# Routed experts in units of 256 rows, with weights split once and kept in DRAM as halves

## The chip, the cores and the metric

The kernel runs on one core of a Trainium2 chip. The metric is the device time of one execution in microseconds. Matrix work is done by TensorE (PE; the loading of its stationary operand is PEld), elementwise work by VectorE (DVE), ScalarE (ACT) and GpSimd (POOL); SyncE (SP) issues most transfers. Each engine runs its own list of instructions in order and waits on semaphores for the others.

## What is computed

The residual `x` is [4, 512, 512] in f32. Eight blocks are added to it one after the other; the change lies in the first three.

```python
x = x + _L0_xattn_ref(ctx_512, _layernorm(x), W, b)      # 0.6 * sigmoid(si + sj + b) + 0.4 * layernorm(x)
x = x + _L0_ffn_ref(_layernorm(x), gate_w, wg, wu, wd, sg, su, sd)
x = x + _L1_xattn_ref(ctx_512, _layernorm(x), Wq, Wk, gamma_raw)
... # five more blocks

def _L0_ffn_ref(h, ...):          # 2048 rows of 512, 32 experts of width 192, 6 of them for each row
    topk_w, topk_i = top_k(sigmoid(h @ gate_w), 6)       # weights normalised, combined below
    routed = sum over the 6: topk_w * (silu(h @ wg[e]) * (h @ wu[e])) @ wd[e]
    return routed + (silu(h @ sg) * (h @ su)) @ sd       # shared expert of width 384

# in _L1_xattn_ref: sim is [4, 512, 512]
threshold = top_k(sim, 153)[0][:, :, -1:]
A_learned = sigmoid(sim) * (sim >= threshold)            # then symmetrised and scaled
```

## The kernel before

The residual stays in SBUF as `xres`. The program is a sequence of stages, each with a barrier behind it.

**Setup** (from L242) loads the inputs and makes the projections of the similarity (`proj_hi`, `proj_lo`). **L0** (from L378) runs once for each of the four batches in a hardware loop: first sum, layernorm, the rows `h` stored in DRAM as f32 (`h_rows`), f32 transposes of them into `hT_hi` and `hT_lo` (an f16 high half and the f16 remainder), and router logits. **Routing** (from L460) picks 6 experts for each row and gives each of the 12,288 choices a slot: the slots are divided into `UNITS` = 56 units of 512 rows, each of one expert. There are 12,288 / 512 = 24 units of work and up to 32 more because each expert begins a unit of its own; unused rows have an index out of range, and their transfers are skipped.

**Shared expert** (from L781): 8 groups `m` (4 batches by 2 halves of the width). Its two weight sets are loaded and split here too. POOL writes the slot table to DRAM with 96 small indirect transfers (L795) and reads it back (L799). DVE also searches 2 of the 16 similarity tiles.

**Routed experts** (from L1008): for each unit, SP loads the expert's f32 weights (`load`, 5 transfers, 1.31 MB, into one buffer pair `wup_f`, `wdn_f`). ACT makes the f16 high halves (`split_hi`, L666 to L670) and DVE the low ones (`split_lo`, L681). POOL gathers 4 tiles of 128 rows (`gather`, an index copy L981 and an indirect transfer L984 for each) and scatters 4 (`scatter`, L996). PE turns the rows with 16 f32 transposes (L869) through one PSUM bank `pS`, ACT and DVE copy them out as halves (L911, L916), and PE does 36 matmuls of 512 columns up (`up_columns`: L124, L125, L126, three products for each pair of halves) and 20 down (`down_tile`, L698 to L702). ACT and DVE make the product of silu and up (L714, L720, L722; L729, L732, L737, L739), ACT empties the result (L941). Beside this DVE searches the 153rd largest value of a similarity tile: 20 rounds of MAX8 (L760, the 8 largest) and MATCH_REPLACE8 (L763, strike them out), 5 rounds per unit, one tile per 4 units; `take_similarity` (L750) and `keep` (L770, L773) stand around it.

The order on each engine is written by hand (`pe_step`, `act_step`, `dve_step`): at unit u PE does the up of u + 1 with the transposes of u + 2 between its thirds, then the down of u. DVE's own list is this:

```python
                if ahead == 2:
                    tokens_lo(dve, u + 2, j + 2, 0)
                    split_lo(dve, (j + 2) % 4, u + 4)
```

**The rest** (L1 feed-forward, L2, L3) follows and is not touched.

Of the kernel before, what the change touches and what calls it, by code (L numbers as in the profile page):

```python
# [31 lines left out]
UNITS = 56  # L32
ROWS_T = UNITS * S // P
# [95 lines left out]
def program(nc, x, ctx_512, mask_SxS2_bk1, mask_BxS2_bf0, L0_xattn_W, L0_xattn_b, L0_ffn_gate_w, L0_ffn_wg,  # L129
# [10 lines left out]
    with ExitStack() as whole:  # L140
# [50 lines left out]
        hT_hi = sbe("hT_hi", [P, KC, B * S], F16)  # L191
        hT_lo = sbe("hT_lo", [P, KC, B * S], F16)
# [5 lines left out]
        h_rows = nc.dram_tensor("h_rows", (NT * P, D), F32).ap()  # L198
        table_d = nc.dram_tensor("slot_table", (P * ROWS_T, 2), I32).ap()
        choice_rows = nc.dram_tensor("choice_rows", (NT * P * TOPK, D), F32).ap()  # L200

        first = whole.enter_context(ExitStack())
        def sbe(name, shape, dt=F32):
            return first.enter_context(nc.sbuf_tensor(name, shape, dt))

        ctxs = sbe("ctxs", [P, NT, C])
        ctxT = sbe("ctxT", [P, B * S])
        proj_f = [sbe(f"proj_f{i}", [P, S]) for i in range(2)]
        w0 = sbe("w0", [P, 2])
        b0 = sbe("b0", [P, 1])  # L210
        wj_rep = sbe("wj_rep", [P, P])
        row_term = sbe("row_term", [P, NT])
        proj_w = sbe("proj_w", [P, 4, C])
        proj_wT = sbe("proj_wT", [P, 4, C])
        proj_b = sbe("proj_b", [P, 2])
        gate_f = sbe("gate_f", [P, KC, E])
        gate_hi = sbe("gate_hi", [P, KC, E], F16)
        gate_lo = sbe("gate_lo", [P, KC, E], F16)
# [12 lines left out]
        proj_done = sem("proj_done")  # L231
# [8 lines left out]
        proj_lo_done = sem("proj_lo_done")  # L240

        with ExitStack() as scope, nc.Block() as block:  # L242
# [6 lines left out]
            def _(sp):  # L249
# [11 lines left out]
                sp.dma_start(gam[:, 0:1], L1_xattn_gamma_raw.rearrange("(a c) -> a c", a=1).to_broadcast([P, 1])).then_inc(gamma_in, 16)  # L261
                for b in range(B):
# [15 lines left out]
            def _(pe):  # L278
# [19 lines left out]
                for i in range(4):  # L298
                    for b in range(B):
                        if n >= 2:  # L300
                            pe.wait_ge(proj_done, n - 1)
# [5 lines left out]
            def _(act):  # L307
# [8 lines left out]
                for i in range(4):  # L316
                    for b in range(B):
                        act.wait_ge(proj_ready, n + 1)
                        if n >= 2:
                            act.wait_ge(proj_lo_done, n - 1)  # L320
                        act.activation(proj_f[n % 2][:], pP[n % 2][:], ACT.Identity,
                                       bias=0.0 if i < 2 else proj_b[:, i - 2:i - 1]).then_inc(proj_done, 1)
                        act.wait_ge(proj_done, n + 1)
                        act.activation(proj_hi[i][:, b * S:(b + 1) * S], proj_f[n % 2][:], ACT.Copy)\
                            .then_inc(proj_hi_done, 1)
                        n += 1

            @block.vector
            def _(dve):
# [13 lines left out]
                for i in range(4):  # L343
                    for b in range(B):
                        dve.wait_ge(proj_hi_done, n + 1)
                        dve.tensor_tensor(proj_lo[i][:, b * S:(b + 1) * S], proj_f[n % 2][:],
                                          proj_hi[i][:, b * S:(b + 1) * S], ALU.subtract).then_inc(proj_lo_done, 1)
                        n += 1

# [5 lines left out]
        l0_norm_done = sem("l0_norm_done")  # L355
        x1_done = sem("x1_done")
        h_done = sem("h_done")
        hT_ready = sem("hT_ready")
# [6 lines left out]
        with ExitStack() as scope:  # L365
# [4 lines left out]
            sig = sbl("sig", [P, TPB, S])  # L370
            xn = sbl("xn", [P, TPB, D])
            h = xn
# [3 lines left out]
            pH = psum_banks(scope, "l0hT", KC)  # L376
            pL = psum_banks(scope, "l0log", 1)[0]
            with nc.Fori(0, B) as b, nc.Block() as block:  # L378
                @block.tensor
                def _(pe):  # L380

                    pe.matmul(pC[:], wj_rep[:], ctxT[:, bass.ds(b * S, S)], start=True, stop=True)\
                        .then_inc(col_ready, 1)
# [2064 lines left out]
```

## Time and profile before

| | |
|---|---|
| median of 3 runs | 2886.48 us (2886.05 to 2887.76) |
| the profiled execution | 2886.99 us |
| its span in the profile | 2885.2 us |
| mean granted clock of TensorE | 0.756 |
| PE / DVE / ACT / POOL busy over the span | 67% / 74% / 46% / 26% |
| routed experts, from 340 to 1339.3 us | 999.3 us |

The span runs from the first to the last recorded instruction. An engine's busy share says how much of a stretch it worked; the granted clock is the share of the full 2.4 GHz that PE was given.

### The profile page before, as it was taken

To read this page: it belongs to the slowest core of one execution; us is meant where nothing else is said; L and a number is where in the kernel's file an instruction comes from. 1 tells how busy PE (TensorE), PEld (TensorE's weight loads), DVE (VectorE), ACT (ScalarE), POOL (GpSimd) and SP (SyncE) were. 2 spreads that over 40 slices of the span, in tenths; PEclk is the share of its full clock that TensorE was granted. 3 is DMA by queue.
4 is the path that set the end of the run, shared out by engine and by line. 5 is a ranking of instruction groups with operands and counts; after the bars stand their busy time and mean duration, and the time that the engine had idled before them with its cause. 6 is when DMAs were issued, how large, how long until landed. Compare 5 with 4: busy or idle time off the path is not lost. (4 is left out here: it accounts for less than half of the span.)

```text
span 2885.2 us, 42087 instructions
## 1 busy us (share of the span) xinstructions
PE 1938.4 (67%) x13980; PEld 918.3 (32%) x13988; DVE 2145.7 (74%) x3558; ACT 1317.2 (46%) x1840; POOL 752.8 (26%) x922
## 2 busy tenths in 40 slices
PE   5328689999999999993003342877645686868856
PEld 3213234444444444441002220112421343435523
DVE  4668679999998999896756653113859999999965
ACT  3202145655565556561001110102767777777664
POOL 0027545555555555552410001000100000000000
PEclk7559889999999999997556666888865555555578
DMA  2110146555554232224730004000031010000001
GB/s 92 44 40 1 44 145 184 166 166 171 173 162 131 74 90 73 73 73 158 265 124 0 0 0 169 0 0 0 15 160 45 2 46 2 2 2 2 3 15 44
DMA packets 152473, 213.17 MB, mean 74 GB/s; under 512 B 34242, under 2 KB 111938, under 8 KB 148128
## 3 DMA queue, kind: packets, MB, share of 16 engines
q1 hardware_dynamic: 96484, 152.34, 16.0%
q0 software_dynamic: 38976, 50.83, 6.2%
q10 hardware_dynamic: 16896, 8.39, 1.1%
q8 instruction: 80, 1.31, 0.2%
q14 instruction: 37, 0.30, 0.0%
HBM read 201.46 MB, written 76.87 MB: 96 GB/s over the span
## 5 line engine op out<-in xcount | busy, mean ns | idle before, releaser
L124 PE MATMUL moeU<-hT_hi,wup_hi 128*128 128x512 f16 x768 | 296.6, 386 | 64.0 <-DVE wdn_lo L681 53.5
L126 PE MATMUL moeU<-hT_hi,wup_lo 128*128 128x512 f16 x768 | 295.6, 385 | 0.0
L984 POOL DMA_INDIRECT hT_lo<-h_rows,gather_at x224 | 241.9, 1080 | 202.4 <-POOL gather_at L981 162.9
L2172 DVE TENSOR_TENSOR probs_lo<-probs 128x2048 f16<-128x2048 f32 x128 | 285.0, 2284 | 10.3 <-ACT probs L2111 10.3
L996 POOL DMA_INDIRECT choice_rows<-hT_lo,scatter_at x224 | 240.4, 1073 | 192.5 <-ACT hT_lo L941 130.4
L911 ACT ACTIVATE hT_hi<-moeS 128x512 f16<-128x512 f32 x224 | 133.6, 597 | 337.4 <-PE moeS L869 335.6
L2111 ACT ACTIVATE probs<-pX 128x1024 f32<-128x1024 f32 x256 | 251.2, 1023 | 74.3 <-PE pX L2052 57.3
L125 PE MATMUL moeU<-hT_hi,wup_hi 128*128 128x512 f16 x672 | 257.5, 383 | 0.0
L760 DVE MAX8 sim_top<-dn_t 128x8 f32<-128x512 f32 x320 | 220.3, 688 | 21.8
L869 PE MATMUL moeS<-ident,hT_lo 128*128 128x128 f32 x896 | 165.0, 308 | 94.4 <-DVE hT_hi L916 75.9
L2101 ACT ACTIVATE s<-pX 128x1024 f16<-128x1024 f32 x192 | 183.7, 1021 | 69.2 <-PE pX L2032 68.4
L763 DVE MATCH_REPLACE8 dn_t<-sim_top,dn_t 128x512 f32<-128x512 f32 x304 | 205.7, 677 | 1.6 <-issue 1.2
L124 PEld LDWEIGHTS pX<-values_hi,probs 128*128 128x128 bf16 x2048 | 167.3, 104 | 121.3 <-DVE probs_lo L2172 102.1
L124 PE MATMUL pX<-values_hi,probs 128*128 128x17 f16 x2048 | 179.1, 177 | 21.8 <-DVE probs_lo L2172 21.8
L869 PEld LDWEIGHTS moeS<-ident,hT_lo 128*128 128x128 f32 x896 | 130.4, 209 | 172.3 <-DVE hT_hi L916 105.3
L916 DVE TENSOR_TENSOR hT_hi<-moeS,hT_hi 128x512 f16<-128x512 f32 x224 | 154.4, 689 | 37.4 <-ACT hT_hi L911 28.8
L125 PE MATMUL pX<-values_lo,probs 128*128 128x17 f16 x2048 | 176.3, 175 | 0.0
L126 PE MATMUL pX<-values_hi,probs_lo 128*128 128x17 f16 x2048 | 176.1, 175 | 0.0
L125 PEld LDWEIGHTS pX<-values_lo,probs 128*128 128x128 bf16 x2048 | 168.7, 105 | 0.0
L126 PEld LDWEIGHTS pX<-values_hi,probs_lo 128*128 128x128 f16 x2048 | 167.2, 104 | 0.0
L941 ACT ACTIVATE hT_lo<-moeY 128x512 f32<-128x512 f32 x224 | 128.5, 595 | 70.9 <-PE moeY L702 57.3
L2227 POOL MEMSET minus_magic<- 128x1 f32 x1 | 0.1, 99 | 604.4 <-POOLq L1957 604.4
(386 smaller groups left out, 4372.0 us busy)
## 6 DMA issues: line engine op xcount, KB each, us to landing
choice<-choice_rows SPq DMA_DIRECT2D x16, 1536.0 KB, 8.6
wup_f<-in_L_ffn_wg_dram SPq DMA_DIRECT2D x56, 384.0 KB
wup_f<-in_L_ffn_wu_dram SPq DMA_DIRECT2D x56, 384.0 KB
wdn_f<-in_L_ffn_wd_dram SPq DMA_DIRECT2D x56, 256.0 KB
wdn_f<-in_L_ffn_wd_dram SPq DMA_DIRECT2D x112, 128.0 KB
factor<-in_L_ffn_factors_dram ACTq DMA_DIRECT2D x32, 256.0 KB, 9.0
d_w<-in_L_ffn_d_w_dram SPq DMA_DIRECT2D x2, 4096.0 KB
qT_spill<-qT_stage SPq DMA_DIRECT2D x3, 2048.0 KB, 6.3
```

Of the source, the lines that this page charges most:

```text
L124: pe.matmul(out, lhs_hi, rhs_hi, start=first, stop=False)
L125: pe.matmul(out, lhs_hi, rhs_lo, start=False, stop=False)
L126: return pe.matmul(out, lhs_lo, rhs_hi, start=False, stop=last)
L760: dve.max(sim_top[:], src).then_inc(sel_step, 1)
L763: dve.match_replace(sim_work, sim_top[:], src, NEG).then_inc(sel_step, 1)
L869: mm = pe.transpose(pS[:, c * P:(c + 1) * P], rows[:, t, c::KC], ident[:])
L916: dve.tensor_tensor(tokens_of(1, j, t), pS[:].rearrange("p (c s) -> p c s", c=KC), tokens_of(0, j, t), ALU.subtract).then_inc(xT_lo_done, 1)
L984: pool.indirect_dma_start(out=rows[:, t, :], out_offset=None, in_=h_rows, in_offset=bass.IndirectOffsetOnAxis(ap=gather_at[:, t, 0:1], axi ...
L996: pool.indirect_dma_start(out=choice_rows, out_offset=bass.IndirectOffsetOnAxis(ap=scatter_at[:, t, 1:2], axis=0), in_=out_rows[:, t, :], ...
L2101: act.activation(s16[j % 2][:, 2 * i:2 * i + 2, :], pX[i][:], ACT.Copy).then_inc(s16_done, 1)
L2111: act.activation(probs[(2 * j + odd) % 4][:, 2 * half:2 * half + 2, :], pX[n % 3][:], ACT.Exp, scale=DH ** -0.5).then_inc(exp_done, 1)
L2172: dve.tensor_tensor(probs_lo[h % 3][:], probs[h % 4][:], probs_top[h % 4], ALU.subtract)\
```

## The change

**Units.** T = 256 rows, 80 of them (48 units of work and 32 more). The loop body holds 10 units (`STEPS`); all 16 similarity tiles are searched here, 5 units for each (`PER_TILE`), 4 rounds per unit.

**Weights.** The 32 experts' weights and the two sets of the shared expert are loaded and split once, in 34 jobs that lie in the earlier stages: 3 in setup, 12 in L0, 3 beside routing, 16 beside the shared expert. A job is `load_raw` (SP, 1.31 MB), `pack_hi` (ACT), `pack_lo` (DVE) and `store_packed` (SP, 1.31 MB to DRAM as halves), with two buffers for each step. In the expert stage SP brings one unit's halves in one transfer of 1.31 MB into a ring of 5.

**Rows.** `h_rows` holds both halves in f16, so PE's transposes are f16 and what comes out needs no second subtraction: ACT copies 8 x 128 columns at once. Rows, results and products have two buffers. L0 is unrolled and its batches overlap.

**Stages.** Routing and the shared expert are one block; the shared stage has no search.

```diff
-UNITS = 56
-ROWS_T = UNITS * S // P
+T = 256
+TT = T // P
+UNITS = 80
+ROWS_T = UNITS * T // P
+RING = 5
+RAW = KC * 2 * F + 2 * D
+PACKED = 2 * KC * 3 * P + 4 * D
...
+        h_rows = nc.dram_tensor("h_rows", (NT * P, 2 * D), F16).ap()
...
+        def load_raw(sp, n):
+            if n >= JOBS:
+                return
+            if n >= 2:
+                sp.wait_ge(pack_lo_done, 5 * (n - 1))
...
+        def store_packed(sp, n):
+            if is_shared(n):
+                return
+            e = expert_of(n)
+            sp.wait_ge(pack_lo_done, 5 * n + 5)
+            sp.dma_start(packed_d[e], packed_into(n)).then_inc(packed[e % 2], 16)
+
+        def pack_hi(act, n):
+
+            act.wait_ge(raw_in[n % 2], 80 * (n // 2) + 80)
+            if not is_shared(n) and expert_of(n) >= 2:
+                act.wait_ge(packed[expert_of(n) % 2], 16 * (expert_of(n) // 2))
+            f, h16 = raw_up(n), up_part(packed_into(n), 0)
+            act.activation(h16[:, :, 0:P], f[:, :, 0, 0:P], ACT.Copy, scale=W_SCALE).then_inc(pack_hi_done, 1)
+            act.activation(h16[:, :, P:2 * P], f[:, :, 1, 0:P], ACT.Copy, scale=W_SCALE).then_inc(pack_hi_done, 1)
+            act.activation(h16[:, :, 2 * P:3 * P].rearrange("p c (g f) -> p c g f", g=2), f[:, :, :, P:F],
+                           ACT.Copy, scale=W_SCALE).then_inc(pack_hi_done, 1)
+            act.activation(down_part(packed_into(n), 0), raw_down(n), ACT.Copy, scale=W_SCALE).then_inc(pack_hi_done, 1)
+
...
+                for n in range(SETUP_JOBS):
+                    load_raw(sp, n + 2)
+                    store_packed(sp, n)
...
+                act.wait_ge(x_in, 16 * B)
+                pack_hi(act, l0_job(0, 0))
+                opened(0)
+                for b in range(B):
+                    rows(b)
+                    pack_hi(act, l0_job(b, 1))
+                    if b + 1 < B:
+                        opened(b + 1)
+                    for i in range(2):
+                        act.wait_ge(hT_ready, 4 * b + i + 1)
+                        act.activation(hT_hi[:, 2 * i:2 * i + 2, b * S:(b + 1) * S],
+                                       pH[i][:].rearrange("p (c s) -> p c s", c=2), ACT.Copy).then_inc(hT_hi_done, 1)
+                    pack_hi(act, l0_job(b, 2))
                     act.wait_ge(logits_ready, b + 1)
...
+                for b in range(B):
+                    for i in range(3):
+                        load_raw(sp, l0_job(b, i) + 2)
+                        store_packed(sp, l0_job(b, i))
+                        if i == 0:
+                            sp.wait_ge(h_hi_done, TPB * b + TPB)
+                            sp.wait_ge(h_lo_done, TPB * b + TPB)
+                            sp.dma_start(h_rows.rearrange("(t p) w -> p t w", p=P)[:, b * TPB:(b + 1) * TPB, :], halves)\
+                                .then_inc(h_stored, 16)
...
+                pool.wait_ge(table_filled, 16)
+                pool.wait_ge(placed, 1)
+                for t in range(NT):
+                    for k in range(TOPK):
+                        pool.indirect_dma_start(out=table_d, out_offset=bass.IndirectOffsetOnAxis(
+                            ap=place[:, t, k:k + 1], axis=0), in_=pairs[:, t, k, :], in_offset=None)\
+                            .then_inc(table_written, 16)
...
+                for n in range(FIRST_SHARED, JOBS):
+                    load_raw(sp, n + 2)
+                    store_packed(sp, n)
...
+                        if not isinstance(it, int) or u >= RING:
+                            sp.wait_ge(moe_down_ready, TT * u - TT * (RING - 1))
+                        sp.dma_start(weights[j % RING][:], packed_d[bass.ds(e, 1)].rearrange("a p w -> (a p) w"))\
+                            .then_inc(w_in[j % RING], 16)
...
+                def gather(it, u, j, first=False):
+                    par = j % 2
+                    if not first:
+                        hold(pool, xT_ready, TT * u - TT)
+                    pool.tensor_copy(gather_at[:, par, :, :], table[:, bass.ds(TT * u, TT), :]).then_inc(gather_index, 1)
+                    hold(pool, gather_index, u + 1)
+                    for t in range(TT):
+                        pool.indirect_dma_start(out=rows[par][:, t, :], out_offset=None, in_=h_rows,
+                                                in_offset=bass.IndirectOffsetOnAxis(ap=gather_at[:, par, t, 0:1], axis=0),
+                                                bounds_check=NT * P - 1, oob_is_err=False).then_inc(gathered[par][t], 16)
...
+                def turn(it, u, j, t):
+                    pe.wait_ge(gathered[j % 2][t], 16 * nth(it, j, 2) + 16)
+                    if not isinstance(it, int) or u >= 1:
+                        pe.wait_ge(tokens_done, TT * u - TT + t + 1)
+                    for half in range(2):
+                        for c in range(KC):
+                            at = (half * KC + c) * P
+                            mm = pe.transpose(pT[t][:, at:at + P], rows[j % 2][:, t, half * D + c:(half + 1) * D:KC],
+                                              ident_h[:])
+                    mm.then_inc(xT_ready, 1)
+
...
+                            if i < TT and left >= 2:
+                                turn(it, u + 2, j + 2, i)
+                        if left >= 1:
+                            up(it, u + 1, j + 1, midway)
+                        down(it, u, j)
+                        if j % PER_TILE == PER_TILE - 2 and left >= PER_TILE:
+                            similarity(tile_at(it, j) + 1)
...
+                        tile = tile_at(it, j)
+                        part = j % PER_TILE
+                        if part == 0:
+                            take_similarity(tile)
+                        search(tile, 4 * part, min(4 * part + 2, ROUNDS + 1))
+                        if left >= 1:
+                            products(it, u + 1, j + 1)
+                        search(tile, min(4 * part + 2, ROUNDS + 1), min(4 * part + 4, ROUNDS + 1))
+                        if part == PER_TILE - 1:
+                            keep(tile)
```

DVE in the routed experts of before, the first half of one step (names: `moeS` the turned rows in PSUM, `dn_t` the similarity being searched):

```order
L916 TENSOR_TENSOR hT_hi<-moeS,hT_hi 128x4x128
L681 SCALAR_TENSOR_TENSOR wup_lo<-wup_f,wup_hi 128x4x128 x2
L681 SCALAR_TENSOR_TENSOR wup_lo<-wup_f,wup_hi 128x4x64 x2
L681 SCALAR_TENSOR_TENSOR wdn_lo<-wdn_f,wdn_hi 128x1024
L916 TENSOR_TENSOR hT_hi<-moeS,hT_hi 128x4x128
L760 MAX sim_top<-dn_t 128x8
L763 MATCH_REPLACE dn_t<-sim_top,dn_t 128x512
L916 TENSOR_TENSOR hT_hi<-moeS,hT_hi 128x4x128
L760 MAX sim_top<-dn_t 128x8
L763 MATCH_REPLACE dn_t<-sim_top,dn_t 128x512
L729 SCALAR_TENSOR_TENSOR prod_a<-moeU,silu_a 128x512
L732 SCALAR_TENSOR_TENSOR prod_c<-moeU,silu_c 64x512
```

One more L916, three rounds of L760 and L763, L737 and L739 end that step. DVE in the routed experts of the change, from the second round of a unit to its third:

```order
L1216 MAX sim_top<-dn_t 128x8
L1219 MATCH_REPLACE dn_t<-sim_top,dn_t 128x512
L1192 SCALAR_TENSOR_TENSOR moe_prod_a<-moeU,moe_silu_a 128x256
L1195 SCALAR_TENSOR_TENSOR moe_prod_c<-moeU,moe_silu_c 64x256
L1198 TENSOR_TENSOR moe_acta_lo<-moe_prod_a,moe_acta_hi 128x256
L1201 TENSOR_TENSOR moe_actc<-moe_prod_c,moe_actc 64x256
L1216 MAX sim_top<-dn_t 128x8
L1219 MATCH_REPLACE dn_t<-sim_top,dn_t 128x512
```

The split of weights (L681) and the second copy of the turned rows (L916) are gone from DVE; the two parts of the product follow each other directly and are half as wide, and a unit has two rounds of the search ahead of them and two behind them.

DVE in the shared stage of the change, one group `m` (names: `learned` and `pack_odd` hold raw and packed weights):

```order
L900 SCALAR_TENSOR_TENSOR prod_a<-sharedU,silu_a 128x512
L903 SCALAR_TENSOR_TENSOR prod_c<-sharedU,silu_c 64x512
L906 TENSOR_TENSOR acta_lo<-prod_a,acta_hi 128x512
L908 TENSOR_TENSOR actc<-prod_c,actc 64x512
L297 SCALAR_TENSOR_TENSOR learned<-learned 128x4x128 x2
L297 SCALAR_TENSOR_TENSOR learned<-learned 128x4x64 x2
L297 SCALAR_TENSOR_TENSOR learned<-learned 128x1024
L297 SCALAR_TENSOR_TENSOR pack_odd<-learned,pack_odd 128x4x128 x2
L297 SCALAR_TENSOR_TENSOR pack_odd<-learned,pack_odd 128x4x64 x2
L297 SCALAR_TENSOR_TENSOR pack_odd<-learned,pack_odd 128x1024
L892 SCALAR_TENSOR_TENSOR xres<-sharedY,xres 128x512 x4
```

Two packing jobs have the place that rounds of the search (L760, L763) had in a group of before.

## Rows read from the trace of the kernel before

**Rows 1.** Stages: us, busy (x instructions) of each engine, granted clock, DMA share, GB/s.
```profile
0.00:42.60 42.60, 28.24 (x84) 14.26 (x84) 12.61 (x22) 22.99 (x39) 1.67 (x12) 0.91 0.41 131
42.60:148.80 106.20, 38.89 (x264) 27.59 (x264) 62.79 (x152) 20.36 (x36) 8.10 (x8) 0.53 0.11 40
148.80:194.50 45.70, 3.78 (x4) 1.18 (x4) 42.82 (x126) 0.00 (x0) 1.46 (x6) 0.54 0.01 5
194.50:340.00 145.50, 112.69 (x454) 42.99 (x454) 106.66 (x196) 32.99 (x49) 97.23 (x97) 0.89 0.09 21
340.00:1339.30 999.30, 889.40 (x4074) 411.42 (x4074) 869.87 (x1582) 563.33 (x952) 560.69 (x729) 0.97 0.43 124
1339.30:2885.20 1545.90, 865.43 (x9100) 420.85 (x9108) 1050.95 (x1480) 677.48 (x764) 83.71 (x70) 0.62 0.13 49
```

**Rows 2.** Groups by form, 400 to 1290 us: busy, mean ns, idle before, releaser.
```profile
L984 POOL DMA_INDIRECT hT_lo<-h_rows,gather_at x209 | 226.1, 1082 | 188.8 <-POOL gather_at L981 150.6 <-PE moeS L869 34.8 <-issue 3.5
...
L760 DVE MAX8 sim_top<-dn_t 128x8 f32<-128x512 f32 x262 | 180.2, 688 | 15.3
L763 DVE MATCH_REPLACE8 dn_t<-sim_top,dn_t 128x512 f32<-128x512 f32 x248 | 167.8, 676 | 0.7 <-issue 0.3
L869 PE MATMUL moeS<-ident,hT_lo 128*128 128x128 f32 x832 | 151.2, 304 | 68.9 <-DVE hT_hi L916 64.6 <-ACT dn_t L746 4.2
L916 DVE TENSOR_TENSOR hT_hi<-moeS,hT_hi 128x512 f16<-128x512 f32 x209 | 144.1, 689 | 10.8 <-DVE dn_t L750 4.7 <-ACT hT_hi L911 2.5
...
L681 DVE SCALAR_TENSOR_TENSOR wup_lo<-wup_f,wup_hi 128x256 f16<-128x256 f32 x104 | 39.1, 417 | 0.0
```

**Rows 3.** Timeline of DVE in one step: start us, us, instruction.
```profile
602.76 0.68 DVE L763 MATCH_REPLACE8 dn_t<-sim_top,dn_t 128x512 f32<-128x512 f32 x1
603.35 0.68 DVE L729 SCALAR_TENSOR_TENSOR prod_a<-moeU,silu_a 128x512 f32<-128x512 f32 x1
...
605.40 0.68 DVE L760 MAX8 sim_top<-dn_t 128x8 f32<-128x512 f32 x1
...
606.31 0.68 DVE L763 MATCH_REPLACE8 dn_t<-sim_top,dn_t 128x512 f32<-128x512 f32 x1
607.14 0.69 DVE L760 MAX8 sim_top<-dn_t 128x8 f32<-128x512 f32 x1
```

**Rows 4.** Timeline of PE, small matmuls (2700 us).
```profile
2700.06 0.17 PE L126 MATMUL pX<-values_hi,probs_lo 128*128 128x17 f16 x1
2700.09 0.17 PE L124 MATMUL pX<-values_hi,probs 128*128 128x17 f16 x1
```

**Rows 5.** Timeline of PE, 16-bit transposes (2786 us).
```profile
2787.58 0.66 PE L2261 MATMUL ffnH<-ident_b,hq 128*128 128x128 bf16 x8
```

**Rows 6.** Group of ACT, 2600 to 2885 us, by form.
```profile
L2325 ACT ACTIVATE hqT<-ffnH 128x1024 bf16<-128x1024 bf16 x16 | 16.3, 1019 | 25.4 <-PE ffnH L2261 25.4
```

**Rows 7.** DMA, 400 to 900 us: queue share, and us to landing.
```profile
q1 hardware_dynamic: 39550, 38.18, 25.5%
...
hT_lo<-h_rows,gather_at POOLq DMA_INDIRECT x117, 3.6
```

**Rows 8.** Timeline around the first weight split (194 to 208 us).
```profile
194.55 0.66 SPq L656 DMA_DIRECT2D wup_f<-in_L_ffn_sg_dram  x1
...
202.28 0.63 ACT L666 ACTIVATE wup_hi<-wup_f 128x512 f16<-128x512 f32 x1 [53.65 <-DMA wdn_f<-in_L_ffn_sd_dram]
...
204.92 1.96 DVE L681 SCALAR_TENSOR_TENSOR wup_lo<-wup_f,wup_hi 128x512 f16<-128x512 f32 x4 [10.76 <-ACT wdn_hi L670]
...
206.80 1.22 DVE L681 SCALAR_TENSOR_TENSOR wdn_lo<-wdn_f,wdn_hi 128x1024 f16<-128x1024 f32 x1
```

**Rows 9.** Timeline of POOL: first table write, table read back.
```profile
195.33 1.20 POOL L795 DMA_INDIRECT slot_table<-pairs,place  x1 [44.70 <-POOLq L460]
...
322.33 0.60 POOL L799 DMA_DIRECT2D table<-slot_table  x1 [1.42 <-DMA slot_table<-pairs,place]
```

**Rows 10.** One window of 8 us in the shared stage (columns as Rows 1).
```profile
248.00:256.00 8.00, 3.89 (x10) 1.41 (x11) 7.44 (x15) 1.26 (x2) 6.17 (x7) 0.65 0.03 3
```

More of the change, by code:

```diff
@@ new lines, in sbt, with up_part @@
+        def sbt(name, shape, dt=F32):
+            return turned_scope.enter_context(nc.sbuf_tensor(name, shape, dt))
+        hT_hi = sbt("hT_hi", [P, KC, B * S], F16)
+        hT_lo = sbt("hT_lo", [P, KC, B * S], F16)
+        pack_odd = sbt("pack_odd", [P, PACKED], F16)
+        flat = learned[:].rearrange("p t s -> p (t s)")
+        raw = [flat[:, i * RAW:(i + 1) * RAW] for i in range(2)]
+        pack = [flat[:, 2 * RAW:3 * RAW].bitcast(F16), pack_odd[:]]
+        def up_part(w, half):
+            return w[:, half * KC * 3 * P:(half + 1) * KC * 3 * P].rearrange("p (c f) -> p c f", c=KC)
@@ L375, in program @@
             pC = psum_banks(scope, "l0col", 1)[0]
[L376 removed]
+            pH = psum_banks(scope, "l0hT", KC, F16)
             pL = psum_banks(scope, "l0log", 1)[0]
[L378 to L383, printed above, removed]
[L384 to L389 removed]
+            @block.tensor
@@ L594, in program @@
+                add(SHARED - 1)
+        turned_scope.close()
+        w_in = [sem(f"w_in{i}") for i in range(RING)]
+        moe_up_ready = sem("moe_up_ready")
+        moe_silu_done = sem("moe_silu_done")
+        moe_act_done = sem("moe_act_done")
+        moe_act_hi_done = sem("moe_act_hi_done")
+        moe_act_lo_done = sem("moe_act_lo_done")
+        moe_down_ready = sem("moe_down_ready")
+        evicted = sem("evicted")
         sim_ready = sem("sim_ready")
@@ L629, in program @@
[L629 to L634 removed]
+            weights = [sbl(f"weights{i}", [P, PACKED], F16) for i in range(RING)]
+            rows = [sbl(f"rows{i}", [P, TT, 2 * D], F16) for i in range(2)]
+            xT = [sbl(f"xT{i}", [P, 2 * KC, T], F16) for i in range(2)]
@@ L976, in gather @@
-            def gather(pool, u, first=False):
-                for t in range(TPB):
-                    if not first:
-                        hold(pool, xT_ready, TPB * u - TPB + t + 1)
-                    pool.tensor_copy(gather_at[:, t, :], table[:, bass.ds(TPB * u + t, 1), :]
-                                     .rearrange("p a w -> p (a w)")).then_inc(gather_index, 1)
-                    hold(pool, gather_index, TPB * u + t + 1)
-                    pool.indirect_dma_start(out=rows[:, t, :], out_offset=None, in_=h_rows,
-                                            in_offset=bass.IndirectOffsetOnAxis(ap=gather_at[:, t, 0:1], axis=0),
-                                            bounds_check=NT * P - 1, oob_is_err=False).then_inc(gathered[t], 16)
```

1042 lines of the change are left out of this document (545 added, 497 removed).

## Prediction

> **What bounds the kernel now.** I read the stages first, then the groups of the expert stage, then single steps of it, and last the transfers.
>
> The stages [rows 1] are to be read from their lengths. The routed experts take 999.3 of 2885.2 us, the stages ahead of them 340.0 (42.6 + 106.2 + 45.7 + 145.5), and all that follows 1545.9, which the change leaves alone. In the expert stage PE is busy 889 us and DVE 870, so neither is at rest for long. The groups [rows 2] tell which one is waited for: PE's transposes stood idle 68.9 us, 64.6 of it for DVE's copy of the turned rows (L916), while DVE's own groups hardly wait (10.8, 15.3 and 0.7 us). DVE sets the pace. 262 MAX8 fell into 890 us, 5 to a unit, hence 52.4 units at 17.0 us each; 56 of these are 952 us, and 47 are start and end.
>
> How tightly DVE works is in its timeline [rows 3]: a round of the search takes 1.74 us (605.40 to 607.14), a replacement and the MAX8 that needs it stand 0.83 apart (606.31 to 607.14), and a replacement and an independent instruction 0.59 (602.76 to 603.35).
>
> **The expert stage, priced for DVE.** In a unit of before DVE did 5 rounds, 4 copies of 0.69 (L916), one weight split, and 4 product operations of 0.68. The split is four operations of 1.96 together and one of 1.22 [rows 8], about 3.1 us. Splits and copies, 5.9 of 17.0 us, leave this stage. What stays per unit of the change:
> - two rounds ahead of the product: 1.74 + (1.74 - 0.83 + 0.59) = 3.24
> - the product: 4 operations of 256 columns, at 0.417 by the nearest row of that width (L681 in [rows 2]), 1.67, and some 0.1 for the way to ACT and back: 1.78
> - two rounds behind it: 2 x 1.74 = 3.48
>
> That is 8.50. Five units search one tile: one replacement fewer than 20 rounds would have (-1.0), and three operations to take and keep (3 x 0.59), in all +0.8, or 0.16 for a unit. **8.66 us per unit**, 80 units: 693 us. A unit costs half and there are 1.43 times as many, because up to 32 are there only since each expert begins one of its own.
>
> **Do the others fit in 8.66 us?** PE: 36 matmuls of 256 columns and 10 of 512, and 3 of 512 every fifth unit, are 14,643 columns, at 2.4 GHz 6.1 us; the expert stage had a granted clock of 0.97 [rows 1]. The 16 transposes become 16-bit ones; 8 of these took 0.66 us [rows 5], so with the 0.17 that a single small one shows [rows 4] taken off, 70 ns each, 1.1 us for 16 (the f32 ones read 304 ns each, [rows 2]). With half a us of hand-over: 7.7. POOL: 4 indirect transfers of 1.08 [rows 2], index copies and their hand-overs (idle 188.8 us for 209, 0.9 each): 4.3 + 0.5 + 1.8 + gaps, about 7.0. ACT: two copies of 1.02 [rows 6], two results at 0.63 (as L666 in [rows 8]), four operations of half that width: about 5.5. DMA: 1.31 MB of weights and about 0.8 MB of rows; q1 moved 38.18 MB in 25.5% of 500 us [rows 7], 299 GB/s, so 7.1. All below DVE, none far below.
>
> The tightest chain: POOL gathers for u + 3 only behind its scatter of u - 1, which needs PE's down of u - 1 emptied. From the end of that down: emptying and scatter 3.9 us, index and two gathers 3.2, landing 3.6 [rows 7], in which the first tile is one gather ahead (9.6); then the rest of an up (4.2) and a down (2.1): 16.0 for what may take two units, 17.3. It holds, with 1.3 us to spare. I add 10 us for single late ones, 20 for the start (gather, turn, first up, before the first product) and 3 for the end: **725 us** for 999.3.
>
> **The earlier stages.** They take in 34 packing jobs, and the question is what is free there. A job is 2.6 us of ACT, 3.1 of DVE (202.28 to 208.02 [rows 8]) and 1.31 MB in and, for 32 of them, 1.31 MB out. At 299 GB/s that is 8.8 us of DMA, and DMA is the narrow place. From issue to landed one load took 7.7 us (194.55 to 202.28 [rows 8]); two buffers hide that only while DMA keeps up.
>
> The Trainium skill, "DMA: Bandwidth & Descriptors", section "Bandwidth", gives 341 GB/s for a transfer of 1 MB; by that a job were 7.7 us. The sum does not use it.
> - Setup: DMA was busy 0.41 of 42.6 us, 17.5 us [rows 1]; five loads and three stores add 10.5 MB, 35 us. 52 and some wait: **56**.
> - L0: the arithmetic per batch was 26.5 us, with DVE busy 15.7 of it; it gains three jobs (9.3 on DVE) and overlaps the next batch, so about 24.5. DMA: three loads, three stores, 1.05 MB of rows, 8.9 MB, 29.8 us. I take 29: **116** for 106.2 (bounds 98 and 119).
> - Routing and shared expert: DVE's routing is unchanged and hands over the places 46.5 us in at the latest (148.80 [rows 1] to 195.33 [rows 9]). POOL's 96 writes now wait for that on a semaphore instead of a barrier, and nothing else is in POOL's queue behind them; they took 127.0 us (195.33 to 322.33 [rows 9]), with the table read back some 176 in all. DMA has 16 jobs in eight groups: 140 us behind 46, and a tail of 6: **192** for 191.2. DVE needs 11.8 us per group (2.8 product, 6.2 packing, 2.8 adding), PE 12, beside DMA's 17.5, so what the search of two tiles used is simply given to packing.
>
> In each stage SP's store of job n waits for DVE's part of n, and the load of n + 3 stands behind it, but that load needs DVE's part of n + 1 anyway; the store of a batch's rows waits for both halves, with one load behind it, about 1 us late. Neither is in the sum.
>
> Together 364 for 340, so the packing costs 24 us and lies elsewhere beside work. If nothing covered it, 34 x 8.8 = 299 us would stand open: that is the cover's worth.
>
> **The sum**, against the profiled execution's own 2886.99 us (span 2885.2 and 1.8 around it; the median is 0.5 lower, which I leave out): 56 + 116 + 192 + 725 + 1545.9 + 1.8 = **2637 us**, 250 less.
>
> **The rivals.**
> 1. *The gather chain binds* (2 in 10). DMA's share was 0.43 at 17.0 us a unit [rows 1]; now it is 7.1 of 8.66, 0.82. If a gather lands after 6.5 us instead of 3.6, the chain is 18.9 for two units, 9.45 each, and late ones do more than the 10 us allowed: 63 to 80 us more, **2700 to 2717**. For it: the spare of 1.3 us. Against: the ring of 5 lets weight transfers be early or late.
> 2. *Packing is not hidden* (1.3 in 10). ACT and DVE take jobs in a fixed order, so each late load holds the layernorm behind it. If each of 34 jobs shows 1 us more, **2655 to 2670**. For it: three packing operations stand ahead of the transposes' copies in L0. Against: two raw buffers.
> 3. *PE's clock falls* (1.2 in 10). In the window from 248 us PE was busy 3.89 of 8 us and was granted 0.65 [rows 10]; in the expert stage, busy 0.89, it had 0.97 [rows 1]. Now it is busy about 0.84 with a hole in each unit. At 0.65 throughout, 7.2 / 0.65 = 11.1 us per unit: 2637 + 80 x 2.4 = **2829**; for half of the stage 2733.
> 4. *Slower: the weight loads stick out* (0.3 in 10). A load takes 101 ns (411.42 us for 4074 [rows 1]); a matmul of 512 columns (213 ns at 2.4 GHz) covers it, one of 256 (107 ns) barely, a transpose (53 ns) not. If they did not overlap: 36 x 0.208 + 16 x 0.162 + 2.13 + 0.13 + 0.5 = 12.8 us per unit, 80 x 4.14 = 331 us more: **2968**, slower than before. It decides from 11.8 us per unit on (250 / 80 = 3.1 above 8.66). Against: matmuls of 17 columns started 27 ns apart (2700.06 and 2700.09 [rows 4]), which leaves no room for a load in between, so loads do not queue with their matmuls.
>
> The Trainium skill, "TensorE: Matmul & The Clock Gate", section "LDWEIGHTS (loading the stationary operand)", gives 107 ns for a load of 128 columns, and "Back-to-back issue gap" 81 ns for each matmul of 128 columns in a stream of pairs. By this the up stays at 36 x 107 ns and only the transposes grow, to 1.3 us: PE at 7.9, still below DVE. The trace's 70 ns for a transpose is less than the page's 81, and the row decides.
>
> **How the numbers follow.** The forecast holds with 5 in 10, with its own range of 2605 to 2665: C between 8.4 and 8.8 us per unit (-21, +11), the early stages between 350 and 380. Rivals as above; 0.2 in 10 for something outside them all. Low end: 80 x 8.4 and 350 are 2602; high end: rival 1 whole and rival 3 over half its stage, 2735. Faster by more than 0.2% (6 us, about what a measurement of this kernel tells from no change): 0.96; same 0.01; slower 0.03.
>
> **What would show it.** In the expert stage DVE busy above 0.9 and its MAX8 idle near nothing, 20 of them per 43.3 us; PE waiting for the product (L1192 to L1201) and not for `gathered`; a granted clock above 0.95; ACT's tokens following PE without delay. If PE's transposes wait for the gather, rival 1; if PE is busy above 0.95 with a clock near 1, rival 4. In L0 and the shared stage the first packing operation of ACT waits for DMA, with a DMA share near 0.9. Wrong would be: a stage ahead of the experts over 400 us, or any unit time above 9.5.

## The result and the profile after

The change takes the kernel from a median of 2887.12 us to 2748.65 us (4 runs each, 2746.1 to 2754.87); the ratio is 0.9523, 95% interval 0.9504 to 0.9541. That is 138 us less where 250 were forecast, and outside the range of 2602 to 2735. The profiled execution took 2750.69 us.

The stages of the change, cut at the same places as in [rows 1], within about 1 us (columns as there):

```profile
0.00:58.98 58.98, 32.38 (x85) 15.34 (x85) 21.92 (x38) 21.25 (x36) 1.66 (x12) 0.83 0.76 243
58.98:183.57 124.59, 27.53 (x328) 20.29 (x328) 89.08 (x204) 81.40 (x127) 9.44 (x14) 0.54 0.81 286
183.57:405.13 221.56, 131.48 (x455) 45.65 (x455) 145.58 (x281) 66.02 (x108) 104.08 (x97) 0.76 0.62 212
405.13:1208.18 803.05, 645.88 (x5005) 438.39 (x5005) 616.15 (x1298) 411.12 (x704) 363.72 (x480) 0.93 0.56 194
1208.18:2748.60 1540.42, 862.75 (x9108) 419.75 (x9108) 1051.08 (x1480) 677.38 (x764) 83.77 (x70) 0.63 0.13 49
```

| stage | before | forecast | after | error of the forecast |
|---|---|---|---|---|
| setup | 42.6 | 56 | 59.0 | +3.0 |
| L0 | 106.2 | 116 | 124.6 | +8.6 |
| routing and shared expert | 191.2 | 192 | 221.6 | +29.6 |
| routed experts | 999.3 | 725 | 803.1 | +78.1 |
| rest | 1545.9 | 1545.9 | 1540.4 | -5.5 |

Two stages carry the error. In the routed experts the page of the change shows these groups, beside those of before in [rows 2]:

```profile
L129 PE MATMUL moeU<-xT,weights 128*128 128x256 f16 x960 | 272.1, 283 | 46.2 <-DVE moe_prod_c L1195 45.0
...
L1216 DVE MAX8 sim_top<-dn_t 128x8 f32<-128x512 f32 x320 | 222.4, 695 | 37.7 <-DVE dn_t L1206 2.0
...
L1025 POOL DMA_INDIRECT choice_rows<-out_rows,scatter_at x160 | 163.8, 1023 | 322.3 <-ACT out_rows L1143 275.9
...
L1219 DVE MATCH_REPLACE8 dn_t<-sim_top,dn_t 128x512 f32<-128x512 f32 x304 | 205.6, 676 | 0.8 <-issue 0.6
...
L1013 POOL DMA_INDIRECT rows<-h_rows,gather_at x160 | 167.2, 1045 | 95.2 <-POOL gather_at L1010 68.5
...
L1055 PE MATMUL moeT<-ident_h,rows 128*128 128x128 f16 x1280 | 106.8, 231 | 92.9 <-DMA rows<-h_rows,gather_at 92.9
L1134 ACT ACTIVATE moe_acta_hi<-moe_prod_a 128x256 f16<-128x256 f32 x80 | 33.3, 417 | 208.2 <-DVE moe_prod_a L1192 206.3
```

PE's turning of the rows (L1055) stood idle 92.9 us, now for the gather. Who waits for whom in that stage (engine, its tile and line, what it waits for: us in total, times, longest):

```profile
POOL choice_rows L1025 <- ACT out_rows L1143: 275.9, 65, 8.3
...
PE moeT L1055 <- DMA rows<-h_rows,gather_at: 92.9, 43, 10.3
...
DVE moe_prod_a L1192 <- PE moeU L131: 64.4, 15, 20.6
PE moeU L129 <- DVE moe_prod_c L1195: 45.0, 49, 1.6
...
DVE moe_prod_a L1192 <- ACT moe_silu_c L1128: 12.8, 3, 4.8
```

DVE waited 64.4 us for PE, 20.6 of it for the first product of the stage and 44 in 14 waits. In three more waits, 12.8 us, ACT's silu came last, and ACT had stood 4.7 to 5.4 us before that for PE's late turn of the rows. Together that is 57 us behind the first product, about one wait for each tile of the search. The starts of the 80 products (L1192) in the timeline show it as a pattern: most units take 8.7 us, and at 14 of the 15 places where the search goes to its next tile a unit of 10.2 to 13.9 us is followed by one of 9.6 to 10.1. Here are a regular unit and the long one behind it, on DVE (start, us, instruction, idle before it):

```profile
837.03 0.42 DVE L1192 SCALAR_TENSOR_TENSOR moe_prod_a<-moeU,moe_silu_a 128x256 f32<-128x256 f32 x1
...
845.76 0.42 DVE L1192 SCALAR_TENSOR_TENSOR moe_prod_a<-moeU,moe_silu_a 128x256 f32<-128x256 f32 x1
...
847.63 0.69 DVE L1216 MAX8 sim_top<-dn_t 128x8 f32<-128x512 f32 x1
...
853.78 0.68 DVE L1219 MATCH_REPLACE8 dn_t<-sim_top,dn_t 128x512 f32<-128x512 f32 x1
859.42 0.42 DVE L1192 SCALAR_TENSOR_TENSOR moe_prod_a<-moeU,moe_silu_a 128x256 f32<-128x256 f32 x1 [4.97 <-PE moeU L131]
```

837.03 to 845.76 is 8.73; 845.76 to 859.42 is 13.66, with 4.97 of waiting for PE's up. On ACT, POOL, SP and PE in the same stretch:

```profile
838.38 1.28 ACT L1154 ACT_TABLE_LOAD   x1
839.68 0.63 ACT L1154 ACTIVATE dn_t<-dn_t 128x512 f32<-128x512 f32 x1
840.22 1.07 ACT L1143 ACTIVATE out_rows<-moeY 128x512 f32<-128x512 f32 x2
```

```profile
836.27 1.01 POOL L1013 DMA_INDIRECT rows<-h_rows,gather_at  x1 [0.30 <-issue]
...
842.16 1.04 POOL L1025 DMA_INDIRECT choice_rows<-out_rows,scatter_at  x1 [4.68 <-ACT out_rows L1143]
...
845.58 1.06 POOL L1013 DMA_INDIRECT rows<-h_rows,gather_at  x1 [0.88 <-POOL gather_at L1010]
846.95 1.09 POOL L1013 DMA_INDIRECT rows<-h_rows,gather_at  x1 [0.30 <-issue]
```

```profile
846.00 0.34 SPq L996 DMA_DIRECT2D weights<-packed_weights  x1
```

```profile
852.40 1.04 PE L1055 MATMUL moeT<-ident_h,rows 128*128 128x128 f16 x8 [4.80 <-DMA rows<-h_rows,gather_at]
```

Once per tile ACT loads a table (1.28 us) and computes the tile's sigmoid (0.63) ahead of emptying the down result (840.22). POOL's scatter waits for that and starts at 842.16, the gather behind it at 845.58. PE wants its rows at 847.6. Just between the two gathers, at 846.00, SP issues the next 1.31 MB of weights, and PE can turn the first rows only at 852.40, 6.8 us after that gather's start and 4.80 us after PE came to it. In a regular unit the gather of 834.90 stood 4.1 us ahead of the turn that follows at 839.03.

A count over the units from 6 to 79, taken from the events of the gathers' semaphores in the same trace, shows how the two delays hang together. In the 59 units at other places of the search the first gather landed after 3.4 us in the median and never after more than 4.2. In the 15 units that a sigmoid delays, PE came to the turn 2.0 to 3.1 us after the gather's issue instead of 3.9 (one unit excepted). In 9 of these 15 the weights were issued only 0.1 to 0.6 us behind the gather, and it landed after 5.7 to 7.2 us; in 5 of the other 6 the weights came 1.0 to 1.8 us behind it, and it was the second gather that landed late, after 6.3 to 7.7 us. So the late issue also moved the gather next to a weight transfer.

### The profile page after: what moved, and what is told of

Its sections match the earlier page's. It is cut to its first block and busy times, and to the rows that moved or that the text cites. A ratio compares the mean times of both kernels' runs of the same rounds, so it can differ in the third digit from the quotient of the medians.

```text
span 2748.6 us, 41634 instructions
## 1 busy us (share of the span) xinstructions
PE 1700.0 (62%) x14980; PEld 939.4 (34%) x14980; DVE 1923.8 (70%) x3298; ACT 1257.2 (46%) x1736; POOL 562.7 (20%) x673
## 3 DMA queue, kind: packets, MB, share of 16 engines
q8 instruction: 89, 1.46, 0.2%
## 5 line engine op out<-in xcount | busy, mean ns | idle before, releaser
L129 PE MATMUL moeU<-xT,weights 128*128 128x256 f16 x960 | 272.1, 283 | 46.2 <-DVE moe_prod_c L1195 45.0
L130 PE MATMUL moeU<-xT,weights 128*128 128x256 f16 x960 | 271.7, 283 | 0.0
L131 PE MATMUL moeU<-xT,weights 128*128 128x256 f16 x960 | 271.2, 283 | 0.0
L1122 ACT ACTIVATE xT<-moeT 128x1024 f16<-128x1024 f16 x160 | 163.8, 1024 | 150.0 <-PE moeT L1055 147.6
L1025 POOL DMA_INDIRECT choice_rows<-out_rows,scatter_at x160 | 163.8, 1023 | 322.3 <-ACT out_rows L1143 275.9
L1013 POOL DMA_INDIRECT rows<-h_rows,gather_at x160 | 167.2, 1045 | 95.2 <-POOL gather_at L1010 68.5
L1055 PE MATMUL moeT<-ident_h,rows 128*128 128x128 f16 x1280 | 106.8, 231 | 92.9 <-DMA rows<-h_rows,gather_at 92.9
L1134 ACT ACTIVATE moe_acta_hi<-moe_prod_a 128x256 f16<-128x256 f32 x80 | 33.3, 417 | 208.2 <-DVE moe_prod_a L1192 206.3
L1055 PEld LDWEIGHTS moeT<-ident_h,rows 128*128 128x128 f16 x1280 | 91.6, 117 | 107.8 <-DMA rows<-h_rows,gather_at 68.1
L129 PEld LDWEIGHTS moeU<-xT,weights 128*128 128x128 f16 x960 | 97.7, 102 | 78.9 <-issue 66.8
```

What stands on the lines that cost most here:

```text
L129: pe.matmul(out, lhs_hi, rhs_hi, start=first, stop=False)
L130: pe.matmul(out, lhs_hi, rhs_lo, start=False, stop=False)
L131: return pe.matmul(out, lhs_lo, rhs_hi, start=False, stop=last)
L1013: pool.indirect_dma_start(out=rows[par][:, t, :], out_offset=None, in_=h_rows, in_offset=bass.IndirectOffsetOnAxis(ap=gather_at[:, par, t, ...
L1025: pool.indirect_dma_start(out=choice_rows, out_offset=bass.IndirectOffsetOnAxis(ap=scatter_at[:, par, t, 1:2], axis=0), in_=out_rows[par][ ...
L1055: mm = pe.transpose(pT[t][:, at:at + P], rows[j % 2][:, t, half * D + c:(half + 1) * D:KC], ident_h[:])
```

## The experiments

Each run carries its part of the change as a short diff against the changed kernel. Stage times below are from the profiled execution of each, cut as above. In e1 to e5 the whole gains 6 to 8 us less than the edited stages, mostly because the stages that nobody edited read more than in the profile of the change.

**e1: the sigmoid behind the emptying.**

```diff
-                        if j % PER_TILE == 2:
-                            similarity_sigmoid(tile_at(it, j))
                         evict(it, u, j)
+                        if j % PER_TILE == 2:
+                            similarity_sigmoid(tile_at(it, j))
```

> ACT's sigmoid of a similarity tile, with the table load ahead of it, goes behind the emptying of the down results of that unit. Theory A (once per tile the 1.28 + 0.63 us ahead of the emptying delay the scatter, the gather behind it and PE's turn of the rows): the units of 12 to 14 us, one in five, fall to about 9, 15 tiles x 4 us = 60 us less, some 2690 us. Theory B (gathers land late because 1.31 MB of weights are moving, 6 us from issue instead of 3.6): less than 15 us gained. Theory C (the hardware loop's back edge or DVE's keep and take make the long unit): no change.

Measured: 2709.76 us (2701.1 to 2710.96, 4 runs), 39 less than the change; the expert stage 755.8 for 803.1. At the 15 changes of tile the unit is now 8.7 to 10.0 us; two long ones, of 12.6 and 11.9, stand elsewhere; in each a gather met a weight transfer (landing 6.6 and 7.3 us). In the 15 units that were delayed before, the first gather now lands after at most 4.2 us, with weight transfers as large as before. Theory A holds for most of it, theory C falls.

```profile
PE moeT L1055 <- DMA rows<-h_rows,gather_at: 47.7, 33, 10.7
...
DVE moe_prod_a L1192 <- PE moeU L131: 28.5, 4, 21.0
```

PE still waits 47.7 us for gathers, but DVE waits for PE only 28.5, and 21.0 of this is the first product: the lateness is mostly small enough for PE's slack.

**e2: each gather one unit earlier.**

```diff
-                        if left >= 3:
-                            gather(it, u + 3, j + 3)
+                        if left >= 4:
+                            gather(it, u + 4, j + 4)
                         scatter(it, u, j)
...
                 gather(0, 2, 2)
+                gather(0, 3, 3)
```

> POOL issues the gather of unit u + 4, not u + 3, ahead of the scatter of u (the two row buffers allow it), so that a gather no longer stands behind the emptying that it needs only by its place in the queue. Theories A and B both say that PE's idle time on the gather (92.9 us before turns) goes to under 10 and the expert stage from 804 to about 725 to 735 us, 2670 to 2680 in all; theory C says no change.

Measured: 2699.79 us (2691.28 to 2705.06, 4 runs), 49 less; the expert stage 746.3, 57 less. No unit is long, and the waits confirm it:

```profile
DVE moe_prod_a L1193 <- PE moeU L131: 19.9, 1, 19.9
...
PE moeT L1056 <- DMA rows<-h_rows,gather_at: 11.9, 2, 10.3
```

11.9 us of waiting for gathers are left, 10.3 of them for the first. So all of the 57 us came from gathers that landed after PE wanted them. The gathers did not land sooner: in 16 of the 74 units from 6 on the first one still took 5.2 to 7.2 us. But PE now comes to them 12.5 us after the issue (median), so it costs nothing. The stage did not get to 725 to 735 as expected; the rest of that gap is the sum's own (below).

**e3: a tenth of the weights' bytes.** From unit 10 on each weight transfer moves a tenth of the columns, so the products use stale weights.

```diff
+                        n = PACKED if isinstance(it, int) and it == 0 else PACKED // 10
-                        sp.dma_start(weights[j % RING][:], packed_d[...].rearrange("a p w -> (a p) w"))\
+                        sp.dma_start(weights[j % RING][:, 0:n], packed_d[...].rearrange("a p w -> (a p) w")[:, 0:n])\
```

> Leaves out nine tenths of each weight transfer of the expert stage from unit 10 on, so the products there use stale weights. Theory B: gathers land in 2.1 to 3 us, the long units go, 60 to 75 us less. Theory A: a long unit stays long by at most the 1.9 us of ACT, so part of it goes too, 30 to 45 us. If DMA plays no part: no change.

Measured: 2706.08 us (2702.56 to 2710.42, 4 runs), 43 less; the expert stage 754.1, 49 less. The sigmoid still stands ahead of the emptying and the gather is still issued late, yet from unit 10 on no unit is longer than 10.1 us.

```profile
PE moeT L1057 <- DMA rows<-h_rows,gather_at: 40.6, 19, 10.5
...
DVE moe_prod_a L1194 <- PE moeU L131: 22.9, 3, 21.1
```

DVE's waits behind the first product fall from 57 us to 7 (1.8 for PE and one of 5.6 for ACT's silu); the 5.6 belongs to unit 5, which still has whole weight transfers. How long gathers took to land from 530 to 1130 us, in the change and then in e3:

```profile
DMA to landing us min/median/max: 2.1/4.7/7.7
```

```profile
DMA to landing us min/median/max: 2.1/3.3/4.0
```

The two medians are not of the same gathers. In the change this view knows the landing of one gather in four only, the second ones of even units; in e3 it knows all. From the semaphore events of all gathers with complete records, the medians are 3.5 (121 gathers) and 3.3 (134), nearly equal. What differs is the tail: 35 of the 121 took over 4.1 us, none of the 134.

I had expected 30 to 45 us of theory A and 60 to 75 of theory B, as if the two added. They do not: e1 takes away the late issue (47 us), e3 the slow landing (49), and either is nearly all of e2's 57. In e3 the late issue is still there. PE waits 1.6 to 1.9 us for the first gather in ten of the delayed units, with weights issued 0.1 us behind it in each, but the gather lands after 3.5 to 3.8 us and the wait is hidden in PE's slack. In e1 the slow landing is gone as well, because a gather that is issued on time is clear of the weight transfer. The long unit is made by the delay of ACT, the weight transfer that the delayed gather meets, and the landing of 6 to 7 us that follows.

**e4: adding ahead of packing in the shared stage.**

```diff
                     if m == 0:
                         unit_table()
+                    if m >= 1:
+                        add(m - 1)
                     for n in shared_jobs(m):
                         pack_lo(dve, n)
-                    if m >= 1:
-                        add(m - 1)
```

> In the shared stage DVE adds the down results of group m - 1 ahead of the two packing jobs of m instead of behind them, so PE's next down and ACT's part of the product need not wait for the packing. Theory D (the group of 19.9 us is a chain: adding, down, product halves, two jobs, in turn): the chain gets some 6 us shorter, DMA's 17.5 us per group is next, 8 x 2.4 = about 19 us less, 2730. Theory E (DMA alone sets 19.9 us): no change, within 3 us.

Measured: 2738.76 us (2735.74 to 2745.16, 4 runs), 10 less; the shared stage 204.6 for 221.6, 17 less. The stage gained what theory D said; the whole gained less because the rest read 1546.1 in this profile and 1540.4 in that of the change. In the change a group was a chain, seen on ACT (start, us, instruction, idle before and what ended it):

```profile
383.23 0.63 ACT L806 ACTIVATE acta_hi<-prod_a 128x512 f16<-128x512 f32 x1 [9.87 <-PE sharedY L732]
...
389.16 0.63 ACT L281 ACTIVATE pack_odd<-learned 128x512 f16<-128x512 f32 x1 [2.27 <-DMA packed_weights<-pack_odd]
```

ACT's half of the product waited 9.87 us for PE's down (L732). PE's down waited for DVE's adding (L892), which stood behind both packing jobs; in the change from 225 to 400 us:

```profile
PE sharedY L728 <- DVE xres L892: 42.1, 7, 12.6
```

With e4 another wait is next:

```profile
342.64 0.63 ACT L281 ACTIVATE pack_odd<-learned 128x512 f16<-128x512 f32 x1 [5.91 <-DMA packed_weights<-pack_odd]
...
360.61 0.63 ACT L281 ACTIVATE pack_odd<-learned 128x512 f16<-128x512 f32 x1 [7.13 <-DMA packed_weights<-pack_odd]
```

A group is 16.6 and 18.0 us there (L900 at 331.72, 348.31, 366.28), 17.9 on average for 19.8 in the change, and ACT waits 6 to 7 us in it for a store to leave its pack buffer.

**e5: e1, e2 and e4 together.**

> The sigmoid behind the emptying, the gather of u + 4, and the adding ahead of packing, together. The first two act on the same lateness (each alone took 47 and 57 us off the expert stage), so together no more than the gather alone, within 3 us; the third is in another stage and adds its 17 us. Expert stage 743 to 748 us, shared stage 205, about 2682 us in all. If the first two had causes of their own: 2640.

Measured: 2680.01 us (2675.78 to 2685.34, 5 runs), ratio to before 0.9293 (0.9269 to 0.9316). The expert stage took 745.5 (746.3 with the gather alone), the shared stage 204.1. So the sigmoid's place is worth nothing once the gather is early. This is 69 us better than the change and 205 better than before.

**e6: e5, and each store ahead of the next load.**

```diff
-                    load_raw(sp, n + 2)
                     store_packed(sp, n)
+                    load_raw(sp, n + 2)
```

and the same in setup and L0.

> As the run with three edits, and SP issues the store of job n ahead of the load of n + 2 in every stage (both wait for the same DVE operations). Theory F (a pack buffer comes free late because its store stands behind 1.31 MB of loads): in the shared stage the wait of ACT on the store (6 to 7 us every second job) shrinks, a group goes from 17.3 to about 15 to 16 us, 10 to 18 us less, and L0 gains up to 8. Theory G (DMA's bytes are the limit, at 299 GB/s 17.5 us per group): no change, within 4 us.

Measured: 2679.38 us (2675.76 to 2684.27, 5 runs): no difference. The shared stage fell by 4 us (200.3), setup and L0 rose by 2.8 and 1.7. Theory F falls as a way to gain: ACT's wait for the store became a wait of the same length for the load. Its first packing operation of a job waited, in e5 from 225 to 388 us and in e6 from 225 to 389:

```profile
ACT pack_odd L281 <- DMA packed_weights<-pack_odd: 47.8, 8, 7.3
ACT pack_odd L281 <- DMA learned<-in_L_ffn_wd_dram: 45.7, 1, 45.7
```

```profile
ACT pack_odd L281 <- DMA learned<-in_L_ffn_wd_dram: 89.8, 9, 44.2
```

The one wait of 44 to 46 us lies ahead of the first group in both.

**e7: half the search.** e2 with 2 rounds per unit instead of 4, so the threshold is another value.

```diff
-        ROUNDS = (K_SEL - 1) // 8
+        ROUNDS = 9
...
-                        search(tile, 4 * part, min(4 * part + 2, ROUNDS + 1))
+                        search(tile, 2 * part, 2 * part + 1)
...
-                        search(tile, min(4 * part + 2, ROUNDS + 1), min(4 * part + 4, ROUNDS + 1))
+                        search(tile, 2 * part + 1, 2 * part + 2)
```

> The kernel with the gather of u + 4, with 2 instead of 4 rounds of the search per unit: a tile's threshold is then its 80th value, so the computation is another one. If DVE alone sets the 8.73 us of a unit, a unit falls to the next engine: POOL 7.1, PE 7.3, so 7.3 to 7.6 us, 90 to 110 us less than with all rounds, about 2600. If something else holds it (DMA at 7.1 with contention, PE's clock): less than 50 us.

Measured: 2587.24 us (2585.84 to 2588.63, 2 runs), 113 less than e2. The expert stage took 636.0. Units take 7.4 us, one in five 8.0. The rows of both stages, e7 and then e2:

```profile
430.00:1000.00 570.00, 570.00 (x4736) 400.83 (x4735) 359.50 (x773) 391.20 (x667) 352.09 (x453) 1.00 0.75 259
```

```profile
430.00:1130.00 700.00, 612.32 (x4920) 426.17 (x4921) 600.60 (x1269) 397.04 (x689) 355.67 (x462) 0.98 0.60 211
```

With half the search PE is busy in all 570 us at a granted clock of 1.00, and DVE waits about 2.2 us for it in each unit: 7.4 us are PE's own. With the full search DVE sets 8.73.

**e8: an eighth of the raw loads.** e4 with every load from job 2 on cut to an eighth of its columns, so the packed weights are stale.

```diff
+            f, d = (F, D) if n < 2 else (F // 8, D // 8)
-            sp.dma_start(raw_up(n)[:, :, 0, :], wg.rearrange(...)).then_inc(here, 16)
+            sp.dma_start(raw_up(n)[:, :, 0, 0:f], wg.rearrange(...)[:, :, 0:f]).then_inc(here, 16)
... # the other four transfers likewise
```

> The kernel with the adding ahead of packing, with every raw load from job 2 on cut to an eighth, so the weights packed are stale ones. Half of the packing's bytes are gone. If DMA sets the shared stage and L0 (theory G): a group goes to DVE's 13 us or less, the shared stage from 205 to about 165 to 175, L0 from 122 to about 105, 50 to 60 us less. If the chain of instructions sets them: less than 15 us.

Measured: 2715.74 us (2709.0 to 2728.44, 4 runs), 23 less than e4. The shared stage fell from 204.6 to 190.3, L0 from 125.6 to 118.8. Nearly half of the packing's bytes are gone, and the DMA share of the groups fell (e4 from 225 to 385 us, e8 from 225 to 368):

```profile
225.00:385.00 160.00, 118.24 (x448) 44.03 (x448) 106.48 (x170) 63.50 (x101) 101.88 (x97) 0.84 0.83 276
```

```profile
225.00:368.00 143.00, 110.90 (x442) 42.08 (x439) 101.66 (x161) 62.86 (x101) 98.79 (x93) 0.88 0.54 177
```

21 us went in the two stages, and a group takes 15.3 us on average for 17.9. So DMA sets at least this part of them. The 21 us are a lower bound, since another chain ended the shared stage of e8: DVE's last addition ends at 354.9 and SP has seen the last store land at 357.5. POOL issues the read of the slot table, behind its 96 writes, only at 354.78, and then shows a DRAIN from 358.7 to 366.7. The next stage begins at 367.0. In e4 the same DRAIN ends near 376 and the stage at 388, so it does not bind there. A shared stage under 190 us was therefore out of reach by shorter loads alone, and the 165 to 175 that I expected could not have shown. Both of my extremes (50 to 60, under 15) were wrong.

## Why the prediction was wrong

**What held.** DVE was the bound before and is after: e7 shows it by taking search away. The step "a unit of before costs 17.0 us, a unit of the change half" held: regular units take 8.73. The sign that I had named for a bound by DVE, busy above 0.9, was too strict: in e2, where DVE does set the unit, it is busy 0.86 (600.60 of 700 us), since each round of 1.74 us holds 1.46 of busy time. Rival 4 (weight loads stick out) is dead, as the timeline of PE in the change shows:

```profile
862.45 0.61 PE L1055 MATMUL moeT<-ident_h,rows 128*128 128x128 f16 x8
862.90 0.27 PE L129 MATMUL moeU<-xT,weights 128*128 128x256 f16 x1
863.01 0.27 PE L130 MATMUL moeU<-xT,weights 128*128 128x256 f16 x1
```

Eight transposes took 0.45 us to the next start, 56 ns each, and a matmul of 256 columns 0.11, both at a granted clock of 1.00 and beside weight loads that read 102 to 117 ns; e7's PE needs 7.4 us per unit, where 7.7 were computed. The figure of the Trainium skill that was weighed there ("TensorE: Matmul & The Clock Gate", "Back-to-back issue gap"), 81 ns for a matmul of 128 columns in a stream of pairs, does not agree with these 56 ns. Rival 3 (the clock) did not come: 0.93 over the stage. From 430 to 1130 us it is 0.95 in the change and 0.98 with the gather early, so part of the loss went with PE's waits. That most of the packing is hidden held: 34 jobs that would cost 299 us in the open cost 65 (405.1 for 340.0), but 24 were forecast. That is rival 2, and it came beside rival 1: the stages ahead of the experts took 41 us more than forecast, where rival 2 named 18 to 33. Both signs of being wrong came true too: over 400 us ahead of the experts, and a unit of 9.6 us on average.

**What failed, in the expert stage (78 us).**
- "It holds, with 1.3 us to spare. I add 10 us for single late ones": this is the step that failed. The chain was worked out for a regular unit. The unit in which ACT has the sigmoid and its table load ahead of the emptying was not in it, though the emptying was a term of that chain. The landing was taken as 3.6 us, which fits a gather that is issued on time (3.4) and not one beside a weight transfer (5.7 to 7.2). The trace of before could have warned of it: the 3.6 of [rows 7] covers only the last gather of each unit, 30 of the 117, and the median of all, from the semaphore events, is 5.1. Measured (e2): 57 us, 56 of them between the first and the last product. Rival 1 was this place and named 63 to 80. It gave as cause a DMA share of 0.82 and a slower landing in general. The share was 0.56, and the landing was slow where ACT's order pushed the first gather, or its partner, against a weight transfer.
- The DVE price of 8.66 was 8.50 for a regular unit and 0.16 for a fifth of take and keep. A regular unit is 8.73 and the one with take and keep 9.8; e2's 79 intervals, 6.11 for the first one, are 8.91 on average: 19.5 us more than 79 x 8.66. The last replacement and the product stand 0.71 apart, not 0.59, and take and keep add 1.1 per tile, net of the missing replacement, where 0.8 was counted.
- "20 for the start and 3 for the end": first product 22 us after the stage's begin, and the stage ends 21.3 us after the last product's start, where 3 and the last unit's 8.7 were counted: 11.8 us together. Of the 21.3, 8.7 lie between DVE's last instruction and the next stage's first transfer. POOL shows a DRAIN of 8.7 us in them (from 1198.2), 1.4 us behind its last scatter. Before, the DRAIN at this place took 1.6 us, and the last scatter ended 4.1 us ahead of the next stage, now 11.3. Why the DRAIN is longer no run shows.

The three (56.0 + 19.5 + 11.8, less the 10 allowed) are 77.3 of the 78.1 us. The other 0.8 is a slip of the forecast, whose terms add up to 725.8 and not to 725.

**What failed, in the shared stage (30 us).** I took the largest of three sums (DVE 11.8, PE 12, DMA 17.5) for the time of a group. It took 19.8 on average, since the adding stood behind the packing on DVE, PE's down waited for the adding, and ACT's halves waited for the down. The seven intervals between groups are 16 of the 30 us; 10 lie ahead of the first product (55.7 us into the stage, with 46 in the sum) and 4 behind the last. e4 gains 17 us by moving the adding alone. With it a group is 17.9, close to DMA's 17.5, and e8 shows that what remains is partly DMA. POOL's table, counted at 176 us, took 194 with the DRAIN behind it (to 377.2), but did not bind in the change. The DMA share that I had named as a sign, near 0.9, was 0.75 in the change from 225 to 400 us and 0.83 in e4. How much of the rest is DMA's bytes and how much the order on ACT and DVE is not settled: no run removed the stores as well, and POOL's table ends the stage in e8.

**L0 and setup (12 us).** Taken at 29 us per batch, L0 read 31. e8 gives back 7 of it when the loads are short; the rest was not tested.

**The rest (-5.5 us).** It read 1540.4 in the profile of the change and 1542.0 to 1549.1 in the eight experiments, with 1545.9 before, so it is no effect of the change that these runs can show; its cause was not looked for.

## What to carry to other kernels

A chain with 1 us of slack must be worked out for the worst step of the loop, the one with the extra work of every fifth turn, and not for the regular one; here 1.9 us of ACT in one unit of five cost up to 5. What waits only by its place in a queue (the gather behind a scatter) should be issued as early as its buffers allow: three lines gave 49 us. And where three engines hand work round in a ring, the largest of their sums is a lower bound, not the time: look for which of them does unrelated work (packing) before the result that the others wait for.

## What was not expected of the hardware

How long a gather took to land depended on when it was issued beside a weight transfer. In the change nine first gathers had 1.31 MB of weights issued 0.1 to 0.6 us behind them and landed after 5.7 to 7.2 us. The first gathers at the other places of the search, nearly all with 2 us or more to the next weight transfer, landed after at most 4.2. With the weights cut to a tenth and issued 0.1 us behind, they landed after at most 3.8. So the delays of issue and of landing did not add: the first brought about the second, and removing either one (47 and 49 us) gave nearly the 57 us that issuing a whole unit earlier gave.

The end of a stage had a price of its own. In the change and in all eight experiments POOL's DRAIN took 8.0 us behind the slot table and 8.7 to 8.8 us behind the experts, and at most 1.4 us at the end of any other stage of the change. Both stages have indirect transfers on POOL, but so had the expert stage of before, and its DRAIN took 1.6 us. What makes it long is not shown.
